# Splitting the second expert layer into four groups, with its up-weights split ahead of time

### What is the reference?

```python
x = x + _L0_gnn_ref(_layernorm(x), ...)   # graph convolution over the 32 axis positions, two linear maps, batch norms
x = x + _L0_ffn_ref(_layernorm(x), ...)   # mixture of 8 experts, top 2
x = x + _L1_gnn_ref(_layernorm(x), ...)   # two products with adj, then LSTMs over windows of 1, 2, 3 and 4 positions
x = x + _L1_ffn_ref(_layernorm(x), ...)   # mixture of 8 experts, top 2
```

```python
gate_logits = xf @ Wg + bg                     # (8192, 8)
top_w, top_i = jax.lax.top_k(gate_logits, 2)
top_w = jax.nn.softmax(top_w, axis=-1)
for e in range(8):
    h = gelu(xf @ W1[e] + b1[e])               # 128 -> 512
    out = out + w_dense[:, e:e + 1] * (h @ W2[e] + b2[e])
```

### Which lines change?

The second layer is cut into groups of 24, 16, 16 and 8 tiles, where it had 24, 24 and 16. A fourth slot buffer in DRAM is added, and all buffers are zeroed at the start. The second layer's up-weights are loaded, split into halves and stored to DRAM in 17 steps ("v") that lie earlier in the order; the exchange is then two loads of ready halves, issued once the last first-layer block has been multiplied. The result of a group's last block comes ahead of the wait for the next group's loads. The second group of the first layer is prepared ahead of the LSTM weights' preparation. The scale of a token's normalisation is folded into one factor, so that the split of tokens needs no scale of its own. ORDER is new.

```diff
-GROUPS = ((0, 0, 8), (0, 8, 32), (0, 32, 64), (1, 0, 24), (1, 24, 48), (1, 48, 64))
+GROUPS = ((0, 0, 8), (0, 8, 32), (0, 32, 64), (1, 0, 24), (1, 24, 40), (1, 40, 56), (1, 56, 64))
...
-BUFFER = (0, 1, 2, 1, 2, 0)
+BUFFER = (0, 1, 2, 1, 2, 3, 0)
...
-ORDER = ("............................z.....z....x..xx.xx.z.xzz.z.zxxxx......xx.xx.x.x.xxx..x..x..x.x...xx..x."
...
-         ".x..x...xx.xyxxxxxxxxxxxkzxxzxkxxxxxxxzzxxxxxxyxxxxyykxxxyxxxxxxxykxxxxxxxxxxxxxxxxxxxxxkxkxxkyxxxxx"
-         "xxx.ykkkyyykkk")
+ORDER = ("....................z........z.........x.xx.x.zxxzz.x...x..xvxxxxx..xx..xxxxxvx.xxz..zxvxz.vxx...x.."
...
+         ".xkx.z.x.x.xx.y...xxx.xxkx.xx.xk.x..yxx.k.xkxx.x.xxx.xy.yxx.x.x..yxx...xxkxx.xxxxxxxxxxxxxzxkzxxxkxx"
+         "xxxxxxxxxxxxxxxxxxxkyxxxxyxyxkyxxykky.kkk")
...
-    steps = [("A",)] + prep(0) + [("W",)]
-    for i in range(1, NL0):
+    steps = [("A",)] + prep(0) + prep(1) + [("W",)]
+    for i in range(2, NL0):
         steps += prep(i)
...
+    def result_step(n):
+
+        return [("D", n)] + ([("SW",)] if n + 1 == NB0 else [])
...
-              "v": iter([("V", e) for e in range(E)])}
+              "v": iter([("V", k) for k in range(2 * E + 1)])}
...
             if half % 2 == 0:
+                if late is not None:
+                    plan += result_step(late)
+                    late = None
                 if n in FIRST:
                     plan.append(("L", FIRST.index(n)))
...
-        if late is not None and (half % 2 == 1 if mark == "x" else mark in "kvy"):
-            plan.append(("D", late))
+        if late is not None and mark in "ky":
+            plan += result_step(late)
             late = None
...
+        W1_split = dram("W1_split", (2, P, E, H), F16)
...
-            def load_weights(e):
-                if e >= 2:
-                    sp.wait_ge(weights_low, E + e - 1)
-                sp.dma_start(wstage1[e % 2], fW1[1][e]).then_inc(swap_loaded[e % 2], 16)
...
+            def split_weights(k):
+                e, use = divmod(k, 2)
+                if use:
+                    return
+                if e > 0:
+                    sp.wait_ge(weights_low, E + e)
+                    for low in range(2):
+                        sp.dma_start(W1_split[low][:, e - 1, :], split1[low]).then_inc(split_stored, 16)
+                if e < E:
+                    sp.dma_start(wstage1, fW1[1][e]).then_inc(expert1_loaded, 16)
+
+            def swap_weights():
+                sp.wait_ge(split_stored, 2 * 16 * E)
+                sp.wait_ge(up_done, 2 * NB0)
+                for low in range(2):
+                    sp.dma_start((W1l if low else W1h).rearrange("p e t c -> p (e t c)"),
+                                 W1_split[low].rearrange("p e h -> p (e h)")).then_inc(split_loaded, 16)
+                sp.wait_ge(down_done, NB0)
+                sp.dma_start(W2[:, :, :, :], fW2[1].rearrange("e (t p) d -> p e t d", p=P))\
+                  .then_inc(down_weights_loaded, 16)
+                sp.wait_ge(result_ready, NB0)
+                sp.dma_start(eb2[:, :, :], fb2[1].partition_broadcast(P)).then_inc(down_bias_loaded, 16)
...
-            fill_slots(0)
-            fill_slots(1)
+            for i in range(BUFFERS):
+                fill_slots(i)
...
-                if inst < BUFFERS - 2 and t0 + 4 == end:
-                    fill_slots(inst + 2)
...
-                        pe.wait_ge(weights_low, 2 * E)
+                        pe.wait_ge(split_loaded, 2 * 16)
...
+            def split_weights(k):
+                e, use = divmod(k, 2)
+                if use:
+                    act.wait_ge(expert1_loaded, 16 * (e + 1))
+                    if e > 0:
+                        act.wait_ge(split_stored, 2 * 16 * e)
+                    act.activation(split1[0], wstage1, ACT.Copy, scale=SC).then_inc(weights_high, 1)
...
+            def split_weights(k):
+                e, use = divmod(k, 2)
+                if use:
+                    dve.wait_ge(weights_high, E + e + 1)
+                    stt(split1[1], wstage1, SC, split1[0], ALU.mult, ALU.subtract).then_inc(weights_low, 1)
...
-                stt(lxT[q % 2][:, 4 * P:8 * P], bank(q % 2), SC, lxT[q % 2][:, 0:4 * P], ALU.mult, ALU.subtract)\
+                tt(lxT[q % 2][:, 4 * P:8 * P], bank(q % 2), lxT[q % 2][:, 0:4 * P], ALU.subtract)\
```

More of the change, by code:

```diff
@@ L97, in leave @@
         self.base, self.k, self.i = self.base + self.per * count, 0, None
-ORDER = ("............................z.....z....x..xx.xx.z.xzz.z.zxxxx......xx.xx.x.x.xxx..x..x..x.x...xx..x."
[L101 to L106, removed]
-         ".x..x...xx.xyxxxxxxxxxxxkzxxzxkxxxxxxxzzxxxxxxyxxxxyykxxxyxxxxxxxykxxxxxxxxxxxxxxxxxxxxxkxkxxkyxxxxx"
-         "xxx.ykkkyyykkk")
+ORDER = ("....................z........z.........x.xx.x.zxxzz.x...x..xvxxxxx..xx..xxxxxvx.xxz..zxvxz.vxx...x.."
+         ".x.....y........xvxxxxxxvyxxxxxvxxxxxxxxxkx...xxxxxkx.xxzzzzx.xsxxx.vx..x.xxx.xxxz.zx.xzx.xx.xx.x.x."
+         "xx.xxxxx.zvx.xvx.y..xx.xxx..x..xyyyxvk..xxkxxxs.x.xx.x..k..v.yx..xx..xx..xvk..xx..xs.xx...xxx..xvv.."
+         "x..x..xx.x.k...v.x..xx..xxy..xk.x.xx..x..x..xxx.v.x..x..x..xx....xxsx..x.x...........x..x.x.xxx.x..."
+         "..xx..zxxx.xzz.zzzxx.x.x.y.........xkyxx..xy..kxyyx.s.xx.x..k...x....xx..kx..x..x..x..xxx..x..x.y.x."
+         ".xxx.x.xxx.....xx..sx...xx..x.x.xxx..k...k.x..xx..xxx..xsx.x.xxx..x.xzz.zxy.xx.xx..xkx..xx.yz...xxx."
+         "..k...xx..x..xx..yx.x.xx..kx..xy..xxx..xsx..xx..x..xxy..xx..x...x.y.x...x...yxx.xzxz.xz.....xx..xx.x"
+         ".xkx.z.x.x.xx.y...xxx.xxkx.xx.xk.x..yxx.k.xkxx.x.xxx.xy.yxx.x.x..yxx...xxkxx.xxxxxxxxxxxxxzxkzxxxkxx"
+         "xxxxxxxxxxxxxxxxxxxkyxxxxyxyxkyxxykky.kkk")
 def main_steps():
@@ L308, in graph_moe_kernel @@
         assert NLSTM * 4 * D <= used[0]
-        wstage1 = [area(H) for _ in range(2)]
+        wstage1 = area(H)
+        split1 = [area(H // 2).bitcast(F16) for _ in range(2)]
         hf = [area(HT * BLK)]
@@ L347, in graph_moe_kernel @@
         expert_loaded = sem("expert_loaded")
-        swap_loaded = [sem(f"swap_loaded{i}") for i in range(2)]
+        expert1_loaded = sem("expert1_loaded")
+        split_stored = sem("split_stored")
+        split_loaded = sem("split_loaded")
         down_weights_loaded = sem("down_weights_loaded")
@@ L384, in graph_moe_kernel @@
         deviations_ready = sem("deviations_ready")
-        second_norm_ready = sem("second_norm_ready")
         tokens_high = sem("tokens_high")
@@ L581, in _ @@
                 elif s[0] == "V":
-                    load_weights(s[1])
+                    split_weights(s[1])
+                elif s[0] == "SW":
+                    swap_weights()
                 elif s[0] == "K" and s[1] >= NCH:
@@ L635, in _ @@
             assert nrows == 12
-            pool.wait_ge(weights_high, 3)
+            pool.wait_ge(weights_high, E)
             def fill_slots(i):
@@ L780, in lstm_weights @@
                     elif k == 3:
-                        pe.wait_ge(slots_ready, 1)
+                        pe.wait_ge(slots_ready, 2)
                     for t in range(4):
@@ L1012, in ln_root, with high_half @@
                 root(stat[:, 4, 0:ntiles], stat[:, 3, 0:ntiles], 1.0, 0.0)
[L1014 to L1022, removed]
+            def high_half(e, buf):
+                act.wait_ge(expert_loaded, 16 * (e + 1))
+                act.activation(half_of_weights(e, 0), buf.rearrange("p (t c) -> p t c", t=HT), ACT.Copy,
+                               scale=lng_s[:, bass.ds(e, 1)]).then_inc(weights_high, 1)
             def setup_and_graph0():
@@ L1065, in setup_and_graph0 @@
                     copy_hidden(2 * j + 1, 1)
-                    high_half(0, j, wstage)
+                    high_half(j, wstage)
                 copy_aggregate(NCH - 1, 1)
@@ L1069, in setup_and_graph0 @@
                 copy_hidden(NCH - 1, 1)
-                high_half(0, E - 1, wstage)
+                high_half(E - 1, wstage)
                 root(bnag[:, :, 1], bnag[:, :, 1], 1.0, 0.0)
@@ L1114, in normalise_tokens @@
                     last = act.activation(lnx[:, q % 4 * 4 + t, :], xt[:, t0 + t, :], ACT.Identity,
-                                          bias=stat[:, 1, z:z + 1], scale=prstd[:, 0, z:z + 1])
+                                          bias=stat[:, 1, z:z + 1], scale=stat[:, 5, z:z + 1])
                 last.then_inc(tokens_normed_act, 1)
@@ L1120, in split_tokens @@
                 t0 = 4 * (q - l * NCH)
[L1121 to L1127, removed]
+                if t0 == first and l > 0:
+                    for i, (_, a, b) in enumerate(GROUPS[0:NL0]):
+                        if a < end and b > first:
+                            act.wait_ge(scattered[i], 16 * (b - a) * TOP_K)
                 act.wait_ge(tokens_turned, q + 1)
@@ L1131, in split_tokens @@
                     act.wait_ge(logits_ready, q - 1)
[L1132 to L1139, removed]
```

(32 more changed lines are left out.)

### What does the profiler show before the change?

The page is one execution under the profiler, slowest core; times in us unless marked ns, Lnnn a source line. Parts: engine busy times, 40 slices in busy tenths (PEclk is TensorE's granted clock), DMA queues, the critical chain, the costliest instruction groups (busy, mean ns, idle before and its releaser), DMA issues. The chain is left out here.

```text
span 1290.7 us, 25066 instructions
## 1 busy us (share of the span) xinstructions
PE 1053.7 (82%) x7641; PEld 845.9 (66%) x7641; DVE 747.2 (58%) x2155; ACT 703.8 (55%) x1563; POOL 534.6 (41%) x592
## 2 busy tenths in 40 slices
PE   6889358978999799899897589898698899898940
PEld 4653346867988668678764457777566768797940
DVE  7857787645234656467846755676945467622232
ACT  3756464843566456566654456565556466544410
POOL 2400165767743730000077774000076662276555
PEclk9989558989999899999898898999799999998985
DMA  6640263343444321112225232111122234356632
GB/s 166 214 145 0 65 197 86 103 111 101 115 93 78 77 56 42 28 43 46 51 67 167 84 84 67 29 46 42 32 77 66 76 84 87 73 138 139 137 96 75
DMA packets 180120, 112.45 MB, mean 87 GB/s; under 512 B 105898, under 2 KB 162432, under 8 KB 180000
## 3 DMA queue, kind: packets, MB, share of 16 engines
q1 hardware_dynamic: 159488, 65.06, 20.5%
q0 software_dynamic: 20512, 45.84, 12.4%
HBM read 33.11 MB, written 55.44 MB: 69 GB/s over the span
## 5 line engine op out<-in xcount | busy, mean ns | idle before, releaser
L676 POOL DMA_INDIRECT arena<-slots_out,slot x256 | 248.6, 971 | 155.9 <-issue 97.8
L661 POOL DMA_INDIRECT slots_in<-hid,slot x208 | 204.4, 982 | 252.8 <-DVE slot L1582 189.3
L1206 ACT ACTIVATE hid<-ps,bsum 128x256 f32<-128x256 f32 (+2 forms) x312 | 155.8, 565 | 129.3 <-PE ps L946 88.2
L854 PE MATMUL ps<-hid,W1h 128*128 128x256 f16 x680 | 192.2, 283 | 16.2 <-DMA hid<-slots_in 15.2
L855 PE MATMUL ps<-hid,W1h 128*128 128x256 f16 x680 | 192.2, 283 | 0.0
L1159 ACT ACTIVATE arena<-ps,eb 128x256 f32<-128x256 f32 x340 | 136.8, 474 | 101.2 <-PE ps L856 97.5
L856 PE MATMUL ps<-hid,W1l 128*128 128x256 f16 x680 | 191.9, 282 | 0.0
L1159 ACT ACTIVATE hid<-ps,eb 128x256 f32<-128x256 f32 x340 | 136.5, 473 | 97.7 <-PE ps L856 93.6
L870 PE MATMUL ps<-W,arena 128*128 x1360 | 170.6, 280 | 9.6 <-DVE hid L1604 9.6
L1604 DVE TENSOR_TENSOR hid<-ps,eb 128x256 f32<-128x256 f32 x170 | 72.1, 424 | 182.1 <-PE ps L870 167.1
L661 POOL DMA_INDIRECT slots_in<-arena,slot x48 | 46.4, 966 | 304.6 <-DVE slot L1582 290.9
(11 more groups left out here) (251 smaller groups left out, 1863.1 us busy)
## 6 DMA issues: line engine op xcount, KB each, us to landing
slots_out<-hid SPq DMA_DIRECT2D x170, 128.0 KB
slots_in<-zero POOLq DMA_DIRECT2D x45, 256.0 KB, 6.1
arena<-in_L_ffn_W SPq DMA_DIRECT2D x16, 256.0 KB, 3.1
arena<-slots_out,slot POOLq DMA_INDIRECT x256
out<-x_tok SPq DMA_DIRECT2D x16, 256.0 KB
slots_in<-hid,slot POOLq DMA_INDIRECT x208, 2.3
hid<-slots_in SPq DMA_TRANSPOSE x170
eb<-in_L_ffn_b SPq DMA_DIRECT2D x2, 512.0 KB, 11.8
```

What stands on the lines that cost most here:

```text
L661: pool.indirect_dma_start(slots_in[b], bass.IndirectOffsetOnAxis(ap=slot[:, l, k, t:t + 1], axis=0), lnh[t // 4][:, t % 4, :], None).then_ ...
L676: pool.indirect_dma_start(ygat[:, t % (4 * RINGC), k, :], None, slots_out[inst], bass.IndirectOffsetOnAxis(ap=slot[:, l, k, t:t + 1], axis ...
L854: mm(o, wh, b[:, 0:BLK], start=True, stop=False)
L1206: act.activation(gate[:, gt, 0:w], ps[:, gt, 0:w], ACT.Tanh, scale=(1.0 if gt == 2 else 0.5) / (SC * HSC), bias=bsum[:, (p - 1) * 4 + gt:( ...
```

### What were the times without the change?

| quantity | value |
|---|---|
| time, median of 3 runs | 1289.23 us (1289.14 to 1291.54) |
| profiled execution: its own time | 1292.49 us |
| profiled execution: span | 1290.7 us |
| TensorE matmul busy | 1053.7 us (82%) |
| VectorE busy | 747.2 us (58%) |
| ScalarE busy | 703.8 us (55%) |
| GpSimd busy | 534.6 us (41%) |
| granted TensorE clock, mean | 0.919 |
| expert blocks | 170 |

### What happened to the run time?

Faster: a run takes 1.3% less time than it did.

The kernel after takes 1275.45 us (1274.74 to 1277.5), the kernel before beside it 1290.38 us. It is 15 us faster by these medians, where 24 were forecast. The ratio of the runs is put at 0.9869, with a 95% interval of 0.9846 to 0.9893, which is a gain of 14 to 20 us. The profiled execution took a span of 1273.0 us, against 1290.7 us before.

The account below looks back on a forecast made before the run. The prediction took TensorE to set the pace where the change acts, with the last group's gathers behind it. Terms of +21.7, -15 and -31 us made about -24 us from 1289.2, so 1265 us, range 1242 to 1288.

Parts of the forecast that it names:

- The tail: Behind the last block: 16 gathers follow in place of 32, about -15 us, all on the path that ends the run.
- the store at 1238.50 us: End of the chain of waits: read as storing the last result, closing ten expert blocks in 31.0 us.
- Seven more blocks: Second layer on TensorE: rounded-up block counts grow by seven blocks of 3.1 us, +21.7 us, which cannot be avoided.
- Recovered idle time: TensorE, mainly around the up-weights' exchange: ready weights and earlier groups let blocks fill idle time, -31 us.
- the 27 us of idle time around the weight exchange: TensorE worked 53.0 of 80 us around the up-weights' exchange; blocks were to fill most of those 27 us.
- a few: LSTM weight preparation, moved behind the first blocks: may give a few more us of recovered TensorE idle time.
- The forecast's other side: Forward-moved blocks only push the recurrent chain back, no idle time recovered: about 1296 us; chance of slower 0.12.

### Why the direction was right and the gain smaller than forecast

The main cause of the gain is the shorter tail. With the last group at 8 tiles, 16 gathers on GpSimd follow the last block in place of 32, and the time behind TensorE's end falls from 49.9 to 31.1 us. When 16 gathers, with the combinations that use them, were put back behind the last block and all else was left, the kernel took 1294.9 us: 19.4 us more, and no faster than before the change (1293.5 us beside it).

Point by point, against the forecast of 21.7 - 15 - 31 = -24 us:

- **The tail was forecast at -15 us and measured -18.8 us in the traces, -19.4 us by putting it back.** The mechanism was right, the price a little low: it was taken from busy time, 0.95 us for a gather, where the gathers follow one another at 1.25 us. 16 x 1.25 is 20 us. With these 16 gathers put back, TensorE ended at 1242.1 us, as in the kernel after, and 49.9 us followed it, as before the change. (The forecast also took the store at 1238.50 us for that of the last result; it is that of the last block but one, and the last down products ended at 1240.8 us.)
- **Seven more blocks were forecast at +21.7 us.** TensorE did become busy for 18.2 us more (1053.7 to 1071.9 us). But the forecast called this unavoidable at 3.1 us a block, and that is not what taking them away gives back: with the seven left out TensorE was busy for 21.1 us less, the forecast's price, and the time fell by only 5 us. The last group can't start before its rows are scattered; its first block started at 1191.8 us with the blocks left out and at 1191.6 us with them, and TensorE only waited longer for it, 12.1 us in place of 4.1. TensorE's end came 6.1 us earlier, which is the price of the last group's two blocks; the five ahead of it had filled time in which TensorE would have been idle.
- **Recovered idle time was forecast at -31 us and measured -17 us (187 to 170 us ahead of TensorE's end). This is the step that failed, by its size.** The forecast took nearly all of the 27 us of idle time around the weight exchange as recoverable, and "a few" from moving the LSTM weights' preparation. It was the other way round. Putting the old exchange back cost 7 us; putting the LSTM weights' preparation back ahead of the second group cost 9 to 10 us. Both did so by delaying the recurrent units: the last unit's first product came 6.6 and 11.2 us later, and TensorE's end 6.8 and 11.2 us later.

These two costs add up to about 17 us, but that is not an account of the 17 us in the traces. With both moves in place and the seven blocks left out, TensorE was idle for 185.0 us up to its end, hardly less than the 187 us before. So nearly all the idle time that went was filled by the seven added blocks: this term did little more than give back what the added blocks cost, where the forecast had it pay for them and 9 us besides. If the two costs add, what the two moves gave was lost again elsewhere. The last recurrent unit started at 1048.0 us, where it started at 1014.9 us before, with 20 more blocks ahead of its end in the new order; how much of that is the finer groups and how much the order stays open, as no run put back either alone.

Why the exchange gave only 7 us: between 640 and 800 us TensorE worked 131.4 us after and 123.8 us before, so 29 us of idle time were left there. The ready halves are no longer what it waits for: without their loads the time stayed at 1275.8 us. Nor is it GpSimd's scatter alone: with half of it left out, the scatter ended 30 us earlier and the first second-layer block still started at 705.7 us, against 705.3. In that run the block's loads stood behind a bias load that held SyncE's queue for 12 us, and the block itself behind an LSTM step that waited 4.2 us for VectorE. So the exchange had been the last of several waits that end within 17 us of one another (the bias load at 697.5 us and the LSTM step at 703.8 us in that run, the scatter at 700 us in the kernel after, the last split at 714.6 us with the old exchange); when it went, the next one took its place. That these other waits, above all the recurrent chain's own, keep the remaining 29 us is what the rows point to; no run took the chain's waits away, so their share isn't measured.

The sum by the traces is +18.2 - 17.1 - 18.8 = -17.7 us, the difference of the spans (1290.7 to 1273.0). Against the forecast the idle time missed by 14 us; the blocks and the tail missed by 3.5 and 3.8 us the other way, which was luck and brought the forecast nearer. TensorE's end hardly moved, from 1240.8 to 1241.9 us: blocks and recovered idle time cancel, and the tail is what is left. Seen from the last group the same sum reads otherwise: its first block starts at 1191.6 us where it started at 1165.8 us, 25.8 us later, but it has 15 blocks to go in place of 23, which at 3.1 us each is 24.8 us less, and half the gathers.

The forecast's other side, that no idle time would be recovered and the time would be 1296 us, did not come.

### What carries over to other kernels?

Look first at the work that follows the busiest engine's end: it is paid in full, and its price is the pitch of the instructions (busy plus the idle gap before each), not their busy time. Before counting idle time around a wait as recoverable, list what else ends shortly after that wait, on the DMA queue, on the scatter and in the serial chain; only the distance to the next of them is gained. Idle time that the change's own extra work fills is no gain: count what is filled by work that was there before. Extra work that is certain to occupy an engine need not lengthen the run, and taking it out need not shorten it: ask which event the last stage starts with, and who sets that.

### What did the runs show of the hardware that was not expected?

One load of 512 KB that spreads a bias to all partitions held SyncE's queue for 11.7 us in the kernel after (683.70 to 695.4 us) and for 12.2 us in the run with half a scatter, and the transposing loads stood behind it:

```profile
683.70 11.74 SPq L588 DMA_DIRECT2D eb<-in_L_ffn_b  x1
701.43 13.46 SPq L547 DMA_TRANSPOSE hid<-slots_in  x6
```

In the kernel after the first of these loads waited for the scatter as well; in the run with half the scatter it came 0.1 us after the bias load let the queue go. The 12 us are not the load's price everywhere. With the two loads of ready halves ahead of it left out, the same load held the queue for 5.4 us, and in the kernel before for 7.2 us:

```profile
685.74 5.36 SPq L583 DMA_DIRECT2D eb<-in_L_ffn_b  x1
```

No run moved this load or took apart what sets its length.
